# A gated recurrence of 2048 steps: blocks without an inner loop, narrow closing products, a different split of the products around the second half

## The chip, the cores and the metric

The kernel runs on one core of a Trainium2 chip. The core has a matrix engine (TensorE, PE in the profile, with its weight loads as PEld), a vector engine (VectorE, DVE), a scalar engine for activations (ScalarE, ACT), GpSimd (POOL) and SyncE (SP), which here only issues DMAs. The engines run side by side and wait for one another through semaphores. The metric is the device time of one execution in microseconds (us); lower is better.

## The reference, cut to what matters

The input x has the shape (2, 2048, 512): two sequences (B = 2) of 2048 steps (T) with 512 features (D). A first layer is a Haar transform whose bands are all multiplied by one gate, so that it reduces to a factor per feature; then x goes through a gated recurrence:

```python
def step(h, xs):
    xzt, xrt, xht = xs
    z = jax.nn.sigmoid(xzt + h @ U_z + vz)
    r = jax.nn.sigmoid(xrt + h @ U_r + vr)
    hh = jnp.tanh(xht + r * h @ U + vh)
    h_new = (1.0 - z) * h + z * hh
    return (h_new, h_new)
...
_, out_t = jax.lax.scan(step, h0, xs)
return x + out_t            # x is already the output of the first layer
```

xzt, xrt and xht are the products of the step's input with W_z, W_r and W; vz, vr and vh do not depend on the step. Each step needs the state h of the step before, so the 2048 steps stand one behind the other, and each has three 512x512 products with only two columns (the two sequences).

## The kernel before, in words

The state is stored with features on the 128 partitions: 4 chunks (K) of 2 columns, 8 columns in all (S). It is split into two halves of 4 columns (HS), written "first" and "second" half below. To keep precision with 16-bit operands, U is stored as a high and a low part (PARTS = 2), and the vectors that multiply it as a high and a low part too. One product tile is a pair of a weight load and a matmul of one part of one 128x128 block of U; each of r, z and h needs 4 x 4 x 2 = 32 of them, 96 in a step. A matmul streams 48 columns (WIDE): the operand's columns, with two of three that are only fill, repeated until 48 are full. A total on VectorE (line 530, "total") then adds the addends of each column, among them the projected input, which ScalarE has put into the same bank before ("seed", lines 363 and 365).

The order inside a step, by engine:

- TensorE (`staggered`, lines 285 to 305, and lines 313 to 316): the r products wait for the first half of the state (semaphore hs0), do all 8 that read it for output half 0, then 6 for output half 1 (`ahead` = 3 pairs), then wait for the second half of the state (hs1), finish output half 0 (r0_mm) and then output half 1 (r1_mm). Then 32 z products (z_mm). Then h in the same manner from r times h, waiting for rh0, and after 8 + 4 products for rh1; it ends with h0_mm and h1_mm.
- VectorE (`step`, line 533): the two r totals; for each half the high part (line 543) and the low part (a scan, line 538) of (1 + tanh) times h; the z total; the first h total; two products with z_keep (563, 564); the second h total; then the new state's parts: high part of the first half (573), low part of the kept state (568), low part of the first half (scan, 538, releases hs0), the same two for the second half (releases hs1), and last the state itself (587, 589).
- ScalarE (`steps`, line 386): a tanh behind each total (line 380), a copy of the last state into the history (399), three seeds for the next step, and z_keep and z_mul (406, 407).

Outside the steps the work is staged in 32 blocks of 64 steps. While a block runs, the inputs of the next are projected: 12 groups (GM), each with 4 fp32 products on TensorE (line 250), one behind each of 4 steps, two copies with a bias on ScalarE (`store_projection`, line 383) and one load of the next weights by SyncE. So each engine's block consists of 4 "turn" steps (TURN), written out, and an inner loop of 12 rounds of 5 steps (BODY). In the turn steps VectorE also makes the output of the block before (`make_out`, line 593, behind the first and second step) and the input of the next (`make_y`, line 497, behind the third and fourth), and ScalarE copies and stores. In the last step of each round of 5 ScalarE stores a projection: its first half ahead of the r tanhs, its second half behind the history copy.

Of the kernel before, what the change touches and what calls it, by code (L numbers as in the profile page):

```python
# [13 lines left out]
P = 128  # L14
# [5 lines left out]
def gru_kernel(nc, x, cond, W1, b1, W2, b2, W_z, U_z, C_z, b_z, W_r, U_r, C_r, b_r, W, U, C, b, out):  # L20
# [29 lines left out]
    with ExitStack() as ctx:  # L50
# [164 lines left out]
        def _(pe):  # L215
# [57 lines left out]
            def tile_product(bank, m, g, gm, k, parts, first):  # L273

                n = ADDENDS[g] - 1
                at = k // HC * n * PITCH + k % HC * B * STEP
                runs = parts[:, at:at + n * PITCH].rearrange("p (a c) -> p a c", c=PITCH)[:, :, 0:RUN]
                moving = runs.unsqueeze(1).broadcast_to([P, WIDE // (n * RUN), n, RUN])
                for part in range(PARTS):
                    last = nc.tensor.matmul(bank[:, SLOT * m:SLOT * m + WIDE].rearrange("p (r a c) -> p r a c", a=n, c=RUN),  # L280
                                            u_part[:, g, part, k, gm * P:(gm + 1) * P], moving,
                                            start=first and part == 0, stop=False, skip_group_check=True)
                return last

            def staggered(banks, g, parts, src, name, t1):


                def product(mh, m, k):
                    return tile_product(banks[mh], m, g, mh * HC + m, k, parts, k == 0 and m == 0)

                first, second = ([(m, k) for m in range(HC) for k in range(kh * HC, (kh + 1) * HC)] for kh in range(2))
                ahead = 3 if g == R else 2

                pe.wait_ge(s[src + "0"], t1)
                for m, k in first:
                    product(0, m, k)
                for m, k in first[:ahead]:
                    product(1, m, k)
                pe.wait_ge(s[src + "1"], t1)
                for m, k in second:  # L300
                    last = product(0, m, k)
                last.then_inc(s[name + "0_mm"], 1)
                for m, k in first[ahead:] + second:
                    last = product(1, m, k)
                last.then_inc(s[name + "1_mm"], 1)

            def steps(t0, count, proj=None, turn=None):
                for u in range(count):
# [4 lines left out]
                    for m in range(K):  # L313
                        for k in range(K):
                            last = tile_product(ps_z, m, Z, m, k, h_part, k == 0 and m == 0)
                    last.then_inc(s["z_mm"], 1)
# [32 lines left out]
        def _(act):  # L349
# [36 lines left out]
            def steps(t0, count, ring, turn=None, proj=None):  # L386

                for u in range(count):
# [28 lines left out]
                    if turn is not None and u == 3:  # L417
                        put_out(turn)
# [222 lines left out]
```

## Time and profile before

| | |
|---|---|
| median of 3 runs | 6746.29 us (6745.73 to 6750.2) |
| the profiled execution | 6750.98 us, of which the span of the profile is 6748.3 us |
| granted TensorE clock over the span | 0.996 of full speed |
| busy share of the span | PE 88%, PEld 83%, DVE 75%, ACT 52%, POOL 0% |
| share of the chain that ended last | PE 69%, DVE 27%, issue 3% |

How to read it: "busy" counts the time in which an engine executes at least one instruction; matmuls overlap, so that a busy PE may still have room. The chain is the line of work, followed back from the last instruction, in which each piece waited for the one before; "issue" is time in which an engine waited for nothing that the profile shows. A time of one instruction in a row contains its latency: on VectorE and ScalarE the next instruction usually starts some 0.1 us before the one before has ended.

### The profile page before, as it was taken

The numbers are of one execution on the slowest core, as the hardware profiler recorded it, in microseconds if no ns is written. First come the engines' busy times: TensorE is split into PE (matmuls) and PEld (weight loads), VectorE is DVE, ScalarE is ACT, GpSimd is POOL, SyncE is SP. The second block draws the span as 40 slices with busy tenths as digits, with TensorE's granted clock in tenths as the row PEclk, the third lists the DMA queues.
The fourth block names the chain that finished last, engine by engine and source line by source line (L and its number), as shares of the span: only waits on it lengthen the run. The fifth ranks groups of instructions, "written<-read, shape, count | busy, mean of one in ns | idle before, by whom it ended". The sixth has DMA issues, their size and how long they took to land.

```text
span 6748.3 us, 483417 instructions
## 1 busy us (share of the span) xinstructions
PE 5970.5 (88%) x200232; PEld 5568.9 (83%) x200232; DVE 5039.8 (75%) x37041; ACT 3502.0 (52%) x23403; POOL 3.9 (0%) x20
## 2 busy tenths in 40 slices
PE   8888888888888888888888888888888888888888
PEld 7888888888888888888888888888888888888887
DVE  5777777777777777777777777777777777777777
ACT  3555555555555555555555555555555555555555
POOL 0000000000000000000000000000000000000000
PEclk8999999999999999999999999999999999999999
DMA  2000000000000000000000000000000000000000
GB/s 82 19 19 16 19 17 19 17 19 16 19 17 19 17 17 17 19 19 16 17 19 19 17 19 16 19 17 19 17 19 16 19 17 19 17 17 19 17 19 17
DMA packets 80315, 129.97 MB, mean 19 GB/s; under 512 B 12336, under 2 KB 18480, under 8 KB 80304
## 3 DMA queue, kind: packets, MB, share of 16 engines
q1 hardware_dynamic: 80304, 129.81, 5.6%
q8 instruction: 8, 0.13, 0.0%
q14 instruction: 3, 0.02, 0.0%
HBM read 20.46 MB, written 8.65 MB: 4 GB/s over the span
## 4 chain that ended last, share of the span: by engine, by line
PE 69%; DVE 27%; issue 3%; ACT 0%; DVEq 0%; SPq 0%; DMA 0%
PE pair_r L280 28%; PE ps_z L280 23%; PE pair_h L280 17%; DVE pair_h L530 8%; DVE h_part L563 5%; DVE h_part L538 5%; DVE h_part L573 3%; DVE h_part L568 3%; DVE keep L564 2%; DVE rh_part L538 0%; DVE rh_part L543 0%; DVE pair_r L530 0%; PE ps_z L238 0%; ACT r_scan L380 0%; DMA u_raw<-in_L_cond_U 0%
## 5 line engine op out<-in xcount | busy, mean ns | idle before, releaser
L280 PEld LDWEIGHTS pair_r<-h_part,u_part 128*128 128x128 f16 x65536 | 1772.7, 96 | 1084.5 <-DVE h_part L538 1080.4
L280 PE MATMUL pair_r<-h_part,u_part 128*128 128x48 f16 x65536 | 1991.5, 183 | 732.7 <-DVE h_part L538 721.2
L280 PE MATMUL pair_h<-rh_part,u_part 128*128 128x48 f16 x65536 | 2000.7, 184 | 19.4
L280 PE MATMUL ps_z<-h_part,u_part 128*128 128x48 f16 x65536 | 1961.9, 183 | 0.0
L280 PEld LDWEIGHTS pair_h<-rh_part,u_part 128*128 128x128 f16 x65536 | 1783.2, 96 | 66.5 <-DVE rh_part L538 27.2
L280 PEld LDWEIGHTS ps_z<-h_part,u_part 128*128 128x128 f16 x65536 | 1782.4, 96 | 0.0
L380 ACT ACTIVATE r_scan<-pair_r 128x4 f32<-128x4 f32 x4096 | 683.5, 176 | 2009.9 <-DVE pair_r L530 1894.8
L530 DVE TENSOR_REDUCE pair_h<-pair_h 128x4 f32<-128x12 f32 x4096 | 722.0, 176 | 698.2 <-PE pair_h L280 698.2
L530 DVE TENSOR_REDUCE pair_r<-pair_r 128x4 f32<-128x20 f32 x4096 | 723.3, 186 | 598.6 <-PE pair_r L280 500.6
L380 ACT ACTIVATE th_z<-ps_z 128x8 f32<-128x8 f32 x2048 | 364.0, 178 | 950.0 <-DVE ps_z L530 950.0
L538 DVE TENSOR_TENSOR_SCAN rh_part<-r_scan,rh_part 128x12 f16<-128x12 f32 x4096 | 748.0, 183 | 140.5
L538 DVE TENSOR_TENSOR_SCAN h_part<-n_scan,h_part 128x12 f16<-128x12 f32 x4096 | 749.6, 183 | 69.8
L380 ACT ACTIVATE n_scan<-pair_h 128x4 f32<-128x4 f32 x4096 | 722.2, 176 | 102.9 <-DVE pair_h L530 0.4
L250 PE MATMUL ps_p<-y_next,w_stage 128*128 128x128 f32 x3072 | 718.1, 316 | 0.0
L543 DVE SCALAR_TENSOR_TENSOR rh_part<-r_scan 128x4 f16<-128x4 f32 x4096 | 657.7, 161 | 68.9 <-ACT r_scan L380 60.3
L573 DVE TENSOR_TENSOR h_part<-n_scan 128x4 f16<-128x4 f32 x4096 | 686.1, 168 | 0.1
L250 PEld LDWEIGHTS ps_p<-y_next,w_stage 128*128 128x128 f32 x3072 | 458.2, 188 | 0.0
L399 ACT ACTIVATE hist<-r_scan 128x8 f32 x2048 | 445.3, 217 | 0.8
L530 DVE TENSOR_REDUCE ps_z<-ps_z 128x8 f32<-128x40 f32 x2048 | 416.6, 203 | 0.5 <-PE ps_z L280 0.5
L407 ACT ACTIVATE n_scan<-th_z 128x8 f32<-128x8 f32 x2048 | 401.7, 196 | 0.0
L589 DVE TENSOR_TENSOR r_scan<-keep,zn 128x8 f32<-128x8 f32 x2048 | 348.5, 170 | 70.5
L406 ACT ACTIVATE z_keep<-th_z 128x8 f32<-128x8 f32 x2048 | 394.0, 192 | 0.0
(72 smaller groups left out, 3034.9 us busy)
## 6 DMA issues: line engine op xcount, KB each, us to landing
w_stage<-w_in SPq DMA_DIRECT2D x384, 256.0 KB, 2.3
x_tok<-in_x SPq DMA_DIRECT2D x68, 128.0 KB, 2.6
out_dram<-o_tok SPq DMA_DIRECT2D x66, 128.0 KB, 2.3
mlp_w<-in_L_cond_W SPq DMA_DIRECT2D x2, 1024.0 KB, 6.8
u_raw<-in_L_cond_U_r SPq DMA_DIRECT2D x1, 1024.0 KB, 5.9
u_raw<-in_L_cond_U_z SPq DMA_DIRECT2D x1, 1024.0 KB, 8.2
u_raw<-in_L_cond_U SPq DMA_DIRECT2D x1, 1024.0 KB, 10.8
w_in<-in_L_cond_W_r SPq DMA_DIRECT2D x4, 256.0 KB, 9.6
```

The source lines that it names most:

```text
L250: return nc.tensor.matmul(bank[:, col:col + P], weight[:, k, :], y_next[:, k * B:(k + 1) * B, :].rearrange("p b t -> p (b t)"), start=(k = ...
L280: last = nc.tensor.matmul(bank[:, SLOT * m:SLOT * m + WIDE].rearrange("p (r a c) -> p r a c", a=n, c=RUN), u_part[:, g, part, k, gm * P:(g ...
L380: A(to, bank[:, SUM:SUM + n], ACT.Tanh, scale=scale_reg[g]).then_inc(s[done], 1)
L399: A(hist[:, :, bass.ds(prv, 1)], h_cur.unsqueeze(2), ACT.Copy)
L406: A(z_keep[:, :], th_z[:, :], ACT.Copy, scale=-0.5, bias=0.5).then_inc(s["z_keep"], 1)
L407: A(z_mul, th_z[:, :], ACT.Copy, scale=H_SCALE / 2, bias=H_SCALE / 2)
L530: return V.tensor_reduce(bank[:, SUM:SUM + m * B].rearrange("p (m b) -> p m b", b=B), cols(bank, g, 0, m).rearrange("p m a b -> p m b a"), ...
L538: V.tensor_tensor_scan(part_of(parts, count, hf, hi + 1), factors[:, half[hf]].rearrange("p s c -> p (s c)"), part_of(parts, count, hf, hi ...
L543: V.scalar_tensor_tensor(place(rh_part, PARTS, hf, 0), r_scan[:, half[hf], 1], 1.0, h_cur[:, half[hf]], ALU.add, ALU.mult).then_inc(s[f"rh ...
L563: V.tensor_tensor(keep_place(0), by_half(z_keep[:, :]), by_half(h_cur), ALU.mult)
L573: V.tensor_tensor(place(h_part, 2 * PARTS, hf, NEW), z_mul[:, half[hf]], n_scan[:, half[hf], 1], ALU.mult).then_inc(s[f"nhi{hf}"], 1)
L589: V.tensor_tensor(h_cur, keep[:, :], zn[:, :], ALU.add).then_inc(s["h_ok"], 1)
```

## The change

Four things are changed.

1. VectorE and ScalarE have no inner loop any more: all 64 steps of a block are written out, and only the loop over the 32 blocks is left. TensorE and SyncE keep their inner loops.
2. The last product of each total streams only what the total reads: 24 columns for r and z, 12 for h, in place of 48.
3. `ahead` now counts single products, and is 5 for r and 3 for h, where it was 3 and 2 pairs (6 and 4 products).
4. The side work of the blocks has moved. On VectorE the outputs and inputs (`make_out`, `make_y`) stand between the z total and the first h total of the block's steps 1 to 4 (counted from 0), not behind steps 0 to 3. On ScalarE the step that stores a projection stores both halves behind the r tanhs, seeds r behind z_mul, and copies the history behind the z seed.

```diff
-            def tile_product(bank, m, g, gm, k, parts, first):
+            def tile(bank, m, g, gm, k, part, parts, first=False, closing=False):
                 n = ADDENDS[g] - 1
                 at = k // HC * n * PITCH + k % HC * B * STEP
-                runs = parts[:, at:at + n * PITCH].rearrange("p (a c) -> p a c", c=PITCH)[:, :, 0:RUN]
-                moving = runs.unsqueeze(1).broadcast_to([P, WIDE // (n * RUN), n, RUN])
...
+                repeats, run = (1, B * STEP) if closing else (WIDE // (n * RUN), RUN)
+                runs = parts[:, at:at + n * PITCH].rearrange("p (a c) -> p a c", c=PITCH)[:, :, 0:run]
...
-                ahead = 3 if g == R else 2
+                first, second = ([(m, k, part) for m in range(HC) for k in range(kh * HC, (kh + 1) * HC) for part in range(PARTS)]
+                                 for kh in range(2))
+                ahead = 5 if g == R else 3
...
+                product(0, first, opens=True)
+                product(1, first[:ahead], opens=True)
                 pe.wait_ge(s[src + "1"], t1)
+                product(0, second, closes=True).then_inc(s[name + "0_mm"], 1)
+                product(1, first[ahead:] + second, closes=True).then_inc(s[name + "1_mm"], 1)
```

On ScalarE (`storing` is true in the fifth step of each round of five):

```diff
-                    A(hist[:, :, bass.ds(prv, 1)], h_cur.unsqueeze(2), ACT.Copy)
-                    if proj is not None and u == K:
-                        store_projection(proj[0], proj[1], 1).then_inc(s["xp_ok"], 1)
+                    if storing:
+                        store_projection(i, other, 0)
+                        store_projection(i, other, 1).then_inc(s["xp_ok"], 1)
+                    else:
+                        keep_state()
                     tanh(th_z[:, :], ps_z, Z, S, "z_sum", t1, "z_th")
-                    seed(pair_r, R, nxt)
+                    if not storing:
+                        seed(pair_r, R, nxt)
...
+                    if storing:
+                        act.wait_ge(s["xp_ok"], act.snap(done + (i + 1)))
+                        keep_state()
                     tanh(n_scan[:, half[1], 1], ps_h[1], H, HS, "h1_sum", t1, "h1_th")
...
-                steps(act.snap(n * TB), TURN, act.snap((n % 2) * TB), act.snap(n + 1))
-                with act.Fori(0, GM) as i:
-                    steps(act.snap(n * TB + i * BODY + TURN), BODY, act.snap((n % 2) * TB + i * BODY + TURN),
-                          proj=(i, other, act.snap(n * GM + i)))
+                steps(act.snap(n * TB), act.snap((n % 2) * TB), other, act.snap(n + 1), act.snap(n * GM))
```

On VectorE:

```diff
                 total(ps_z, Z, K, "z_sum")
+                work()
                 dve.wait_ge(s["h0_mm"], t1)
...
-                steps(dve.snap(n * TB), TURN, turn=(other, n, dve.snap(n + 2)))
-                with dve.Fori(0, GM) as i:
-                    steps(dve.snap(n * TB + i * BODY + TURN), BODY)
+                work = {1: lambda: make_out(0, other), 2: lambda: make_out(1, other),
+                        3: lambda: make_y(0, nb, n), 4: lambda: make_y(1, nb, n)}
+                for u in range(TB):
+                    step(dve.snap(n * TB + (u + 1)), work.get(u, lambda: None))
```

TensorE's order for r and for h in one step, before (the r products write pair_r, the h products pair_h; the last figure is the columns that one matmul writes):

```order
L280 MATMUL pair_r<-h_part,u_part 128x48 [waits s_hs0]
L280 MATMUL pair_r<-h_part,u_part 128x48 x13
L280 MATMUL pair_r<-h_part,u_part 128x48 [waits s_hs1]
L280 MATMUL pair_r<-h_part,u_part 128x48 x17
L280 MATMUL ps_z<-h_part,u_part 128x48 x32
```

and now:

```order
L281 MATMUL pair_r<-h_part,u_part 128x48 [waits s_hs0]
L281 MATMUL pair_r<-h_part,u_part 128x48 x12
L281 MATMUL pair_r<-h_part,u_part 128x48 [waits s_hs1]
L281 MATMUL pair_r<-h_part,u_part 128x48 x6
L281 MATMUL pair_r<-h_part,u_part 128x4x6
L281 MATMUL pair_r<-h_part,u_part 128x48 x10
L281 MATMUL pair_r<-h_part,u_part 128x4x6
L281 MATMUL ps_z<-h_part,u_part 128x48 x31
L281 MATMUL ps_z<-h_part,u_part 128x4x6
```

The wait for the second half of the state stands one product earlier, so 51 products are behind it up to the last z product, where 50 were.

ScalarE's order in a step that stores a projection, before (xp is the projected input, hist the history; the store of the first half stands ahead of these rows):

```order
L380 ACTIVATE r_scan<-pair_r 128x4 [waits s_r1_sum]
L399 ISA
L399 ACTIVATE hist<-r_scan 128x8
L383 ISA
L383 ACTIVATE xp<-ps_p,v_bias 128x64
L380 ACTIVATE th_z<-ps_z 128x8 [waits s_z_sum]
L365 ISA
L365 ACTIVATE pair_r<-xp 128x2x2x2
L406 ACTIVATE z_keep<-th_z 128x8 [waits s_z_th]
L407 ACTIVATE n_scan<-th_z 128x8
L380 ACTIVATE n_scan<-pair_h 128x4 [waits s_h0_sum]
```

and now (12 rows, up to the same place and on to the moved history copy):

```order
L383 ISA
L383 ACTIVATE xp<-ps_p,v_bias 128x64
L380 ACTIVATE th_z<-ps_z 128x8 [waits s_z_sum]
L412 ACTIVATE z_keep<-th_z 128x8 [waits s_z_th]
L413 ACTIVATE n_scan<-th_z 128x8
L365 ISA
L365 ACTIVATE pair_r<-xp 128x2x2x2
L380 ACTIVATE n_scan<-pair_h 128x4 [waits s_h0_sum]
L363 ISA
L363 ACTIVATE ps_z<-xp 128x4x2
L419 ISA
L399 ISA [waits s_xp_ok]
```

The seed of r and the history copy have moved from ahead of z_keep to ahead of the two h tanhs.

VectorE's order around a block's second step before (the make_out of line 593 stands between the old state and the next r total):

```order
L587 TENSOR_TENSOR zn<-n_scan 128x8
L589 TENSOR_TENSOR r_scan<-keep,zn 128x8 [waits s_zn_ok]
L593 ISA
L593 SCALAR_TENSOR_TENSOR oT<-hist,y_cur 128x256
```

and now, where it stands behind the z total:

```order
L536 TENSOR_REDUCE ps_z<-ps_z 128x8 [waits s_z_mm]
L600 ISA
L600 SCALAR_TENSOR_TENSOR oT<-hist,y_cur 128x256
L536 TENSOR_REDUCE pair_h<-pair_h 128x4 [waits s_h0_mm]
L570 TENSOR_TENSOR h_part<-z_keep,r_scan 128x2x4 [waits s_z_keep]
```

VectorE's whole program grows from 209 such rows to 1196, ScalarE's from 163 to 1036, since each of the 64 steps stands in it once.

## Rows read from the trace of the kernel before

**Rows 1.** The chain of one plain step, in order of time: start us, us, what.

```profile
3015.55 0.97 PE pair_r L280 x32
3016.52 0.80 PE ps_z L280 x32
...
3018.76 0.55 PE pair_r L280 x15
```

**Rows 2.** Timeline of the same step: start us, us, engine, line, operation, out<-in.

```profile
3017.36 0.21 DVE L530 TENSOR_REDUCE ps_z<-ps_z 128x8 f32<-128x40 f32 x1
3017.60 0.18 ACT L380 ACTIVATE th_z<-ps_z 128x8 f32<-128x8 f32 x1 [0.50 <-DVE ps_z L530]
...
3017.90 0.18 DVE L530 TENSOR_REDUCE pair_h<-pair_h 128x4 f32<-128x12 f32 x1 [0.33 <-PE pair_h L280]
...
3018.06 0.18 DVE L563 TENSOR_TENSOR h_part<-z_keep,r_scan 128x8 f16<-128x8 f32 x1
...
3018.22 0.17 DVE L530 TENSOR_REDUCE pair_h<-pair_h 128x4 f32<-128x12 f32 x1
3018.32 0.17 DVE L573 TENSOR_TENSOR h_part<-n_scan 128x4 f16<-128x4 f32 x1
...
3018.43 0.17 ACT L380 ACTIVATE n_scan<-pair_h 128x4 f32<-128x4 f32 x1
3018.52 0.18 DVE L538 TENSOR_TENSOR_SCAN h_part<-n_scan,h_part 128x12 f16<-128x12 f32 x1
...
3018.84 0.18 DVE L538 TENSOR_TENSOR_SCAN h_part<-n_scan,h_part 128x12 f16<-128x12 f32 x1
```

**Rows 3.** VectorE's timeline over the next round: states, and two r totals.

```profile
3019.13 0.17 DVE L589 TENSOR_TENSOR r_scan<-keep,zn 128x8 f32<-128x8 f32 x1
3019.52 0.44 DVE L530 TENSOR_REDUCE pair_r<-pair_r 128x4 f32<-128x20 f32 x2 [0.23 <-PE pair_r L280]
...
3022.38 0.17 DVE L589 TENSOR_TENSOR r_scan<-keep,zn 128x8 f32<-128x8 f32 x1
3022.93 0.27 DVE L530 TENSOR_REDUCE pair_r<-pair_r 128x4 f32<-128x20 f32 x2 [0.39 <-PE pair_r L280]
...
3025.73 0.17 DVE L589 TENSOR_TENSOR r_scan<-keep,zn 128x8 f32<-128x8 f32 x1
...
3035.39 0.17 DVE L589 TENSOR_TENSOR r_scan<-keep,zn 128x8 f32<-128x8 f32 x1
```

**Rows 4.** One block, state to state: window: us, busy us (instructions) by engine.

```profile
2992.88:3201.15 208.27, 184.88 (x6257) 172.41 (x6254) 156.60 (x1157) 109.16 (x731) 0.00 (x0) 1.00 0.05 18
```

**Rows 5.** VectorE's timeline: first r total of the block; a make_out and what follows.

```profile
2993.53 0.27 DVE L530 TENSOR_REDUCE pair_r<-pair_r 128x4 f32<-128x20 f32 x2 [0.47 <-PE pair_r L280]
...
2996.51 0.42 DVE L593 SCALAR_TENSOR_TENSOR oT<-hist,y_cur 128x256 f32<-128x256 f32 x1
2996.86 0.32 DVE L530 TENSOR_REDUCE pair_r<-pair_r 128x4 f32<-128x20 f32 x2
```

**Rows 6.** ScalarE's timeline in a step that stores a projection.

```profile
3020.09 0.22 ACT L399 ACTIVATE hist<-r_scan 128x8 f32 x1
3020.26 0.32 ACT L383 ACTIVATE xp<-ps_p,v_bias 128x64 f32 x1
```

**Rows 7.** DMA queues from 60 to 105 us: queue, kind: packets, MB, share.

```profile
q8 instruction: 6, 0.10, 0.9%
q14 instruction: 3, 0.02, 0.1%
```

**Rows 8.** The page, part 6: a small transfer, KB, median us from issue to landing.

```profile
x_tok<-in_x SPq DMA_DIRECT2D x68, 128.0 KB, 2.6
```

**Rows 9.** DMA queues from 200 to 6700 us: the only queue with packets.

```profile
q1 hardware_dynamic: 63920, 114.59, 5.0%
```

**Rows 10.** ScalarE's timeline in the first block's third step.

```profile
85.99 0.18 ACT L380 ACTIVATE n_scan<-pair_h 128x4 f32<-128x4 f32 x1
86.39 0.18 ACT L363 ACTIVATE ps_z<-xp 128x8 f32 x1 [0.23 <-issue]
```

More of the change, by code:

```diff
@@ new lines, in tile, with product @@
+                to = bank[:, SLOT * m + WIDE - repeats * n * RUN:SLOT * m + WIDE].rearrange("p (r a c) -> p r a c", a=n, c=RUN)
+                return nc.tensor.matmul(to[:, :, :, 0:run], u_part[:, g, part, k, gm * P:(gm + 1) * P],
+                                        runs.unsqueeze(1).broadcast_to([P, repeats, n, run]),
+                                        start=first, stop=False, skip_group_check=True)
+            def staggered(banks, g, parts, src, name, t1):
+                first, second = ([(m, k, part) for m in range(HC) for k in range(kh * HC, (kh + 1) * HC) for part in range(PARTS)]
+                                 for kh in range(2))
+                ahead = 5 if g == R else 3
+                def product(mh, tiles, opens=False, closes=False):
+                    for n, (m, k, part) in enumerate(tiles):
+                        last = tile(banks[mh], m, g, mh * HC + m, k, part, parts, opens and n == 0, closes and n == len(tiles) - 1)
+                    return last
@@ L305, in staggered, with update_gate @@
-                last.then_inc(s[name + "1_mm"], 1)
+                product(0, second, closes=True).then_inc(s[name + "0_mm"], 1)
+                product(1, first[ahead:] + second, closes=True).then_inc(s[name + "1_mm"], 1)
+            def update_gate():
+                tiles = [(m, k, part) for m in range(K) for k in range(K) for part in range(PARTS)]
+                for n, (m, k, part) in enumerate(tiles):
+                    last = tile(ps_z, m, Z, m, k, part, h_part, n == 0, n == len(tiles) - 1)
+                last.then_inc(s["z_mm"], 1)
@@ L312, in steps @@
                     staggered(ps_r, R, h_part, "hs", "r", t1)
[L313 to L316, printed above, removed]
+                    update_gate()
                     staggered(ps_h, H, rh_part, "rh", "h", t1)
@@ L531, in total, with step @@
                                        cols(bank, g, 0, m).rearrange("p m a b -> p m b a"), AX_X, ALU.add).then_inc(s[done], 1)
-            def step(t1):
+            def step(t1, work):
                 def low(parts, count, hi, hf, factors, done):
@@ L594, in make_out @@
                                        y_cur[:, half[part], :], ALU.mult, ALU.add).then_inc(s["o_sum"], 1)
[L596 to L611 removed]
+            with dve.Fori(0, NB) as n:
+                other, nb = dve.snap(((n + 1) % 2) * TB), dve.snap(n + 2)
+                work = {1: lambda: make_out(0, other), 2: lambda: make_out(1, other),
+                        3: lambda: make_y(0, nb, n), 4: lambda: make_y(1, nb, n)}
+                for u in range(TB):
+                    step(dve.snap(n * TB + (u + 1)), work.get(u, lambda: None))
             dve.wait_ge(s["copied"], 1)
```

47 lines of the change are left out of this document (11 added, 36 removed).

## The prediction

> **What bounds the kernel now.** I read the page's chain first: 69% on TensorE, 27% on VectorE, ScalarE nowhere (the table above). Then the chain and the timeline of one plain step, one that neither stores a projection nor starts a round; the reader should see a ring that closes after 3.21 us (3018.76 less 3015.55) [rows 1]. TensorE starts r when the first half's scan has landed, and runs r and z without a gap, 25 ns a product (0.80 us for 32) [rows 1]. The z total starts 1.81 us after r did; then ScalarE's tanh at 3017.60, its seed of r and z_keep, line 563 at 3018.06 as z_keep has ended, the second h total at 3018.22, the first half's scan at 3018.52, ended 3018.70, and 0.06 later TensorE starts r again [rows 1, 2]. The chain names PE for h, but h is not what the first half waits for longest: line 573 at 3018.32 starts 0.10 behind the second h total, VectorE's ordinary spacing [rows 2]. So the ring goes through z, by ScalarE's three steps, though the chain hides them.
>
> A second ring runs nearly as tight, through the second half: second h total 3018.22, tanh 3018.43, line 573, scan at 3018.84, ended 3019.02, seen by TensorE some 0.055 later at 3019.075 [rows 2]. TensorE asks for it with its 15th product, 14 x 0.025 = 0.35 us after 3018.76, a little less for the first pair: 3019.105 [rows 1]. The second half thus has 0.03 us to spare.
>
> The third view is the sequence of states over a round of five. From 3019.13 to 3035.39 it takes 16.26 us; the step that stores takes 3.25, the step behind the inner loop's branch 3.35 [rows 3]. In that step the first r total starts 0.55 us after the state, against 0.39 in the step before (3019.52 after 3019.13): VectorE's branch costs 0.16 there [rows 3]. A block takes 208.27 us [rows 4].
>
> **The products (parts 2 and 3).** Ring one: the last z product streams 24 columns instead of 48, at 2.4 GHz (granted clock 1.00 [rows 4]) 10 ns less; h0 comes up to 40 ns earlier (one product of 25, 36 columns of 15), of which line 573 can use only what lies between 0.10 and the closest spacing on that engine, about 0.08: 0.02. Together up to 27 ns a step. Ring two: the wait stands one product earlier, so one more product lies between it and z. Before, from the 15th load at 3015.895 to the z total 3017.36 it was 1.465; now 1.465 + 0.025 - 0.010 = 1.48. From the z total to the second half's arrival is 3019.075 - 3017.36 = 1.715 [rows 1, 2]. The sum is 3.195; restarting may take some ns, so I take 3.1975. That is longer than ring one's 3.185, so ring two becomes the bound: TensorE, which today never waits for hs1, will stand for it some 0.02 us. The gain is 0.0125 us a step, not 0.027. Bounds: 0 (the spare was less than I read, or the restart costs 15 ns) to 0.027.
>
> The Trainium skill (TensorE: Matmul & The Clock Gate, Single matmul latency) gives (398 + N) / 2.4 ns for an isolated matmul at full clock. For 48 columns that is an estimate of 186 ns, and 10 and 15 ns less for 24 and 12 columns, the same as what I take from the clock; the sum does not change by it.
>
> **The inner loops (part 1, gain).** With no branch on VectorE and ScalarE the top step's surplus of 0.15 goes; so does that of the step behind it, about 0.03 (16.26 less 3.25, 3.35 and twice 3.21 leaves 3.24), in which it runs off. What is late next is ring two, as in every step. TensorE's own inner branch stays; it stands ahead of its wait for the first half, where TensorE stands idle in every step, and costs nothing. The block's own branch stays on both engines: its first r total starts 0.65 after the state that opens the block, 0.26 more than a plain one; I keep 0.25 [rows 4, 5].
>
> **The moved side work (part 4).** make_out and make_y take VectorE's issue for 0.35 (2996.86 less 2996.51), just where the next r total is due; what that costs today is in the 208.27. Now they stand in the gap between z total and first h total, 0.54 us in a plain step (3017.90 less 3017.36), some 0.06 less with h0 earlier; z total and side work occupy 0.13 + 0.35 of it [rows 2, 5]. It fits or just misses; 0.01 for each of the four. In the storing step the two stores of 0.32 start behind the second r tanh and end some 0.1 us before the z total's tanh is due, no cost [rows 6]. But the seed of r (0.11 of ScalarE's time) now stands ahead of the first h tanh and the history copy (0.22, spacing 0.14) ahead of the second. In a plain step the second h tanh has no room: its total's end is its start. I work out +0.06 on the first half and +0.08 to +0.11 on the second, which ring two passes on in full; the spared seed ahead of z_keep returns at most 0.02. I take 0.10, against 0.04 today. Bounds 0.04 to 0.14.
>
> **Sum without instruction fetch.** A block: 64 x 3.1975 = 204.64, storing 12 x 0.10 = 1.20, side work 0.04, branch 0.25: 206.13, against 208.27: 2.14 less, 68.5 in 32 blocks. From the profiled execution's 6751.0 (span 6748.3 and 2.7 around it) that gives 6682.5; the median lies 4.7 lower, 6678.
>
> **Instruction fetch (part 1, cost).** VectorE executes at least 1157 instructions in a block [rows 4]. Before, its whole program had 209 rows in order, most of them run again and again; now 1196. Between 60 and 105 us, when the code is walked for the first time, nine packets of instructions arrive [rows 7]; from 200 to 6700 us the only queue with packets is that of the data [rows 9]. So all loops of before, TensorE's 9 written-out steps of 192 loads and products among them, stay in the engines; nothing tells whether 1200 VectorE instructions would. By the Trainium skill (Runtime: NRT & Kernel Launch, Instruction fetch mechanics) they don't: 32 KiB or 512 instructions on most engines, 2048 on TensorE, and a taken branch to a target outside the window forces a fetch before execution can go on. The trace of before can't show that branch; it agrees so far as the walk is fetched once. The page also says that kernels prefer to be unrolled fully, since a branch breaks the sequential prefetch. It names no price.
>
> As a mechanism of this kernel: at the end of each block both engines jump back over their whole block, 31 times; they do it side by side, ScalarE earlier, so it counts once, and only 0.2 us of VectorE's time there is spare. Price from below: a packet alone, 0.1% of 16 engines' 45 us over three packets, 0.2 to 0.3 us [rows 7]; hidden, it is nothing. From above: a small transfer from issue to landing, 2.6 us [rows 8]; two in a row, 5. I take 1.3 us, half of that, the data itself being little, and 1.1 net: 31 x 1.1 = 34. The second cost is passing from one piece of code to the next. In the first block ScalarE stopped between 85.99 and 86.39, where 0.10 is usual: 0.30 lost with nothing to wait for [rows 10]. If fetching does that, it returns 8 or 9 times a block; at other times of the walk nothing like it is seen, and ScalarE's idle 0.50 before the z tanh hides some. Bounds 0 to 31 us (8 times a block, six in ten of them outside ScalarE's idle stretches, 0.2 of the 0.3 passed on: 8 x 0.6 x 0.2 x 32); I take 12. Forecast: 6678 + 34 + 12 = 6724.
>
> **Rivals.**
> - Fetching costs more than everything gains (slower). Place: VectorE's jump at the block's end; price: 2.6 us each or two fetches in a row, and the pauses in full. 6678 + 31 x 2.6 + 31 = 6790; the range ends where a jump costs 3.3. It decides from 2.14 us a block for jump and pauses together. For it: the size of the code, the pause [rows 10], and no engine with spare time at that place. Against: the instruction packets are few and short for what they carry [rows 7].
> - Fetching is hidden. Only the 68.5 us remain: 6678; with ring one instead of ring two as the bound, 0.01 x 2048 = 20 less, 6658. Against: a jump can't be fetched in sequence.
> - The products give nothing: the spare of hs1 was smaller than 0.03, and the earlier wait eats what the narrow tile gives. 64 x 0.0125 x 32 = 26 are missing from the forecast: 6750, no change.
>
> **How the numbers follow.** Forecast 0.42, its own range 6695 to 6750; costly fetch 0.31; hidden fetch 0.15; products give nothing 0.12. The range takes in the bounds of the fetch: 6660 to 6810. About 0.2% (13 us) is what can be told from no change: faster is below 6733, slower above 6760. Faster: 0.34 of the forecast, all 0.15, 0.05 of the last: 0.54. Slower: 0.30 and 0.02 of the last: 0.32. The rest, 0.14, is the same.
>
> **What would show it.** States in plain steps 3.195 to 3.20 us apart, and TensorE's second r load of the step waiting for VectorE's line of the second half. No step in a round at 3.35; the storing one at about 3.30. The first r total 0.5 us or less behind the side work's steps' states. Instruction packets in every block on the queue that has three now, and at the block's head an idle VectorE with no releaser of some 1.3 us; if that gap is over 2 us the sum turns, and if the queue stays silent the fetch term is wrong as a whole. Wrong too: a lower granted clock, or an idle TensorE ahead of h.

## The result, and the profile after

The changed kernel takes 6805.63 us in the median of 4 runs (6804.32 to 6808.25), against 6747.57 before (6745.73 to 6750.20). The ratio is 1.0086, 95% interval 1.0069 to 1.0104: slower. The forecast was 6724, and the first rival had 6790 and more.

The page of the changed kernel. Part 1 gives busy us, share of the span and instructions of each engine, part 2 the granted clock in 40 slices, part 3 the DMA queues.

```profile
span 6806.3 us, 480953 instructions
...
PE 5944.1 (87%) x200232; PEld 5586.3 (82%) x200232; DVE 5132.2 (75%) x37041; ACT 3275.6 (48%) x23403; POOL 3.9 (0%) x20
...
q14 instruction: 732, 6.00, 0.3%
q8 instruction: 8, 0.13, 0.0%
```

The work is the same (200232 matmuls), the engines are no busier, and the span is 58 us longer. The queue that brought three packets of instructions in the first 105 us of the kernel before, and none afterwards [rows 7, 9], now brings 732 over the run. VectorE's and ScalarE's code no longer stays in the engines.

The waits of the changed kernel (engine and line, waited for what: us in total, times, longest):

```profile
DVE pair_r L536 <- issue: 89.7, 31, 3.1
...
DVE ps_z L536 <- issue: 38.1, 31, 1.4
```

"issue" is idle time with no releaser, and both happen 31 times, once for each jump from a block's end to its start. These two rows alone hold 128 us. The timeline of one such place, first VectorE and TensorE in the block's first step, then into the second:

```profile
3225.52 0.17 DVE L596 TENSOR_TENSOR r_scan<-keep,zn 128x8 f32<-128x8 f32 x1
...
3225.97 0.95 PE L281 MATMUL ps_z<-h_part,u_part 128*128 128x48 f16 x32
3228.62 0.27 DVE L536 TENSOR_REDUCE pair_r<-pair_r 128x4 f32<-128x20 f32 x2 [2.93 <-issue]
...
3229.50 1.00 PE L281 MATMUL pair_h<-rh_part,u_part 128*128 128x48 f16 x32 [2.58 <-DVE rh_part L544]
...
3230.93 0.21 DVE L536 TENSOR_REDUCE ps_z<-ps_z 128x8 f32<-128x40 f32 x1 [1.21 <-issue]
...
3232.37 1.43 PE L281 MATMUL pair_r<-h_part,u_part 128*128 128x48 f16 x32 [0.92 <-DVE h_part L544]
```

VectorE jumps behind the state of 3225.52. The r total that stood 0.65 behind the state before [rows 4, 5] comes 3.10 behind it. Six instructions later VectorE stops again, for 1.21 us, ahead of the z total, whose products were done at 3226.92. Meanwhile TensorE has nothing to do for 2.58 us. And then the last row: the 32 r products of the next step take 1.43 us, where [rows 1] has 0.97. The windows show why (each: us, busy us by engine, then the granted clock, DMA share and GB/s; they are, to 0.2 us, the block's first step, the second, the third, and the rest):

```profile
3225.32:3232.56 7.24, 3.74 (x105) 3.25 (x102) 2.33 (x19) 1.48 (x11) 0.00 (x0) 0.84 0.02 6
3232.56:3237.06 4.50, 3.94 (x101) 3.84 (x99) 2.88 (x20) 1.80 (x12) 0.00 (x0) 0.50 0.35 117
3237.06:3240.36 3.30, 3.17 (x109) 2.93 (x107) 2.74 (x20) 1.79 (x13) 0.00 (x0) 0.99 0.00 0
3240.36:3435.74 195.38, 173.26 (x5957) 162.96 (x5953) 151.53 (x1101) 97.03 (x697) 0.00 (x0) 1.00 0.05 17
```

When does the clock fall? The same figures for TensorE's idle stretch, for the 0.78 us behind it, and from there to the second step's first product:

```profile
3226.92:3229.50 2.58, 0.00 (x0) 0.00 (x1) 0.68 (x5) 0.47 (x3) 0.00 (x0) 1.00 0.02 6
3229.50:3230.28 0.78, 0.78 (x31) 0.78 (x31) 0.19 (x2) 0.00 (x0) 0.00 (x0) 1.00 0.00 0
3230.28:3232.37 2.09, 1.17 (x13) 0.78 (x9) 0.96 (x9) 1.00 (x8) 0.00 (x0) 0.50 0.01 4
```

TensorE's granted clock falls to 0.50, that is 1.2 GHz, 0.78 us after the idle stretch has ended and before the shorter gap of 0.92 us, and stays there until 3237.11, so that the whole second step runs at it. Over 31 blocks the three steps take 7.22, 4.32 and 3.37 us in the mean, 5.32 more than three plain ones. Before they took 3.44, 3.32 and 3.27. So the head of a block costs 4.89 us more than before; the other 61 steps save 2.91 (198.24 to 195.33). The block is 1.98 longer, from 208.26 (208.27 in the block of [rows 4]) to 210.24: 31 x 1.98 = 61, less the 3 that the first block, entered without a jump, gains.

Everywhere else the change does what it should. Three states of the changed kernel, of which the first pair encloses a step with a small pause and the second a plain one:

```profile
3381.27 0.17 DVE L596 TENSOR_TENSOR r_scan<-keep,zn 128x8 f32<-128x8 f32 x1
...
3384.53 0.17 DVE L596 TENSOR_TENSOR r_scan<-keep,zn 128x8 f32<-128x8 f32 x1
...
3387.72 0.17 DVE L596 TENSOR_TENSOR r_scan<-keep,zn 128x8 f32<-128x8 f32 x1
```

A plain step is 3.197 in the median, where [rows 3] had steps of 3.21; no step of a round takes 3.35 any more; and the storing step takes 3.19.

### The profile page after: what moved, and what is told of

The parts are those of the page before. It is cut to its first block, busy times and chain, and to the rows that moved or that the text cites. A ratio compares the mean times of both kernels' runs of the same rounds, so it can differ in the third digit from the quotient of the medians.

```text
span 6806.3 us, 480953 instructions
## 1 busy us (share of the span) xinstructions
PE 5944.1 (87%) x200232; PEld 5586.3 (82%) x200232; DVE 5132.2 (75%) x37041; ACT 3275.6 (48%) x23403; POOL 3.9 (0%) x20
## 4 chain that ended last, share of the span: by engine, by line
DVE 48%; PE 32%; ACT 11%; issue 8%; DMA 0%; SPq 0%; DVEq 0%
PE pair_r L281 30%; DVE rh_part L544 11%; DVE rh_part L549 7%; DVE ps_z L536 6%; DVE pair_r L536 5%; DVE h_part L570 5%; DVE h_part L544 4%; ACT z_keep L412 4%; ACT pair_r L365 4%; DVE pair_h L536 3%; ACT th_z L380 3%; DVE h_part L575 2%; DVE h_part L580 2%; DVE keep L571 2%; PE ps_z L281 1%
## 5 line engine op out<-in xcount | busy, mean ns | idle before, releaser
L281 PEld LDWEIGHTS pair_r<-h_part,u_part 128*128 128x128 f16 x65536 | 1820.5, 96 | 1108.7 <-DVE h_part L544 1103.5
L281 PE MATMUL pair_r<-h_part,u_part 128*128 128x48 f16 (+1 forms) x65536 | 2019.5, 184 | 757.5 <-DVE h_part L544 749.5
L281 PE MATMUL pair_h<-rh_part,u_part 128*128 128x48 f16 (+1 forms) x65536 | 1972.0, 184 | 78.8 <-DVE rh_part L544 78.8
L281 PE MATMUL ps_z<-h_part,u_part 128*128 128x48 f16 (+1 forms) x65536 | 1955.4, 183 | 0.0
L281 PEld LDWEIGHTS pair_h<-rh_part,u_part 128*128 128x128 f16 x65536 | 1815.1, 96 | 83.0 <-DVE rh_part L544 81.8
L380 ACT ACTIVATE r_scan<-pair_r 128x4 f32<-128x4 f32 x4096 | 718.1, 176 | 2287.6 <-DVE pair_r L536 2095.3
L536 DVE TENSOR_REDUCE pair_r<-pair_r 128x4 f32<-128x20 f32 x4096 | 763.8, 187 | 656.8 <-PE pair_r L281 395.7
L380 ACT ACTIVATE n_scan<-pair_h 128x4 f32<-128x4 f32 x4096 | 703.6, 172 | 173.2 <-DVE pair_h L536 18.6
L570 DVE TENSOR_TENSOR h_part<-z_keep,r_scan 128x8 f16<-128x8 f32 x2048 | 367.3, 179 | 105.1 <-ACT z_keep L412 25.0
```

Source lines behind the costliest of these rows:

```text
L281: return nc.tensor.matmul(to[:, :, :, 0:run], u_part[:, g, part, k, gm * P:(gm + 1) * P], runs.unsqueeze(1).broadcast_to([P, repeats, n, r ...
L380: A(to, bank[:, SUM:SUM + n], ACT.Tanh, scale=scale_reg[g]).then_inc(s[done], 1)
L536: return V.tensor_reduce(bank[:, SUM:SUM + m * B].rearrange("p (m b) -> p m b", b=B), cols(bank, g, 0, m).rearrange("p m a b -> p m b a"), ...
L570: V.tensor_tensor(keep_place(0), by_half(z_keep[:, :]), by_half(h_cur), ALU.mult)
```

## The experiments

Every run stands beside runs of the kernel before on the same chip, and the ratios are to those. Twelve kernels were run.

**Is it the fetch? The jump named ahead.** The changed kernel with this edit on both engines:

```diff
-            with dve.Fori(0, NB) as n:
+            with nc.Fori(0, NB, engines=[mybir.EngineType.DVE], hint_back_edge=True) as n:
-            with act.Fori(0, NB) as n:
+            with nc.Fori(0, NB, engines=[mybir.EngineType.Activation], hint_back_edge=True) as n:
```

> The changed kernel with one instruction more at the head of VectorE's and of ScalarE's block loop, which names the jump at the block's end ahead of time (as TensorE's block loop has it in both kernels). Theory A: the 5.3 us that the block's first steps take over a plain step are all a consequence of fetching code behind the jump (2.85 us until the first instruction, 1.2 us until the second piece, the rest from the clock that falls meanwhile). If the jump's target is fetched early, the first piece's wait goes; if the second piece is fetched by then too, the head falls to some 0.3 us: 6806 - 31 x 5.0 = 6651. If only the first wait goes, about 6806 - 31 x 3.5 = 6697. Theory B: the wait has another cause than the fetch (the jump itself, or a semaphore): the time stays at 6806 within 5.

Measured: 6644.58 us (6644.01 to 6647.63), ratio 0.9850 (0.9834 to 0.9867). VectorE's timeline at the same place of the same block:

```profile
3148.89 0.17 DVE L596 TENSOR_TENSOR r_scan<-keep,zn 128x8 f32<-128x8 f32 x1
3149.68 0.27 DVE L536 TENSOR_REDUCE pair_r<-pair_r 128x4 f32<-128x20 f32 x2 [0.62 <-PE pair_r L281]
...
3150.70 0.19 DVE L536 TENSOR_REDUCE ps_z<-ps_z 128x8 f32<-128x40 f32 x1
...
3152.51 0.17 DVE L596 TENSOR_TENSOR r_scan<-keep,zn 128x8 f32<-128x8 f32 x1
```

The r total now stands 0.79 behind the state and the second stop is gone; the step takes 3.62 and the next one 3.2, at full clock. One instruction at the head of each loop is worth 161 us (6805.63 to 6644.58). The heads have 151 of it: the three steps take 10.04 us in the mean in place of 14.91. Some 8 more come from the rest of the block, where two pauses at the borders of pieces of code (below) no longer fall on a busy moment. The code is fetched as before (639 packets over the run), only in time. Theory B falls. The program is otherwise the same, so this run also says what the change is worth without its fetches: 6747.1 less 6644.6, 102.5 us.

**Where does the clock fall from? Work in the idle stretch.** In the block's first step only, between z and h:

```diff
                     update_gate()
+                    if turn is not None and u == 0:
+                        for _ in range(16):
+                            nc.tensor.matmul(ps_p[:, P:4 * P], u_part[:, 0, 0, 0, 0:P], u_part[:, 0, 0, 0, 0:3 * P],
+                                             start=True, stop=True, skip_group_check=True)
```

> The changed kernel with 16 products of 384 columns, written to columns that nothing reads, between z and h of each block's first step, so that TensorE is busy (16 x 0.16 = 2.6 us at 2.4 GHz) where it now waits 2.6 us for VectorE. It changes nothing that VectorE waits for. Theory A: the lower clock in the block's second step (4.32 us where 3.20 is plain) comes from TensorE's idle time behind the jump. Then the granted clock stays at 1.0 and the second step takes 3.2 to 3.3: 31 x 1.1 = 34 us less, 6772, while the first step stays at 7.2. Theory B: the clock falls because the products are narrower or because of the core's total activity: no change of the second step, 6806 or more.

Measured: 6774.32 us (6770.50 to 6775.87), ratio 1.0039 (1.0025 to 1.0054). First and second step of the same block:

```profile
3211.14:3218.30 7.16, 5.66 (x120) 4.22 (x116) 2.23 (x19) 1.47 (x11) 0.00 (x0) 1.00 0.03 10
3218.30:3221.50 3.20, 2.58 (x101) 2.49 (x100) 2.78 (x20) 1.70 (x12) 0.00 (x0) 1.00 0.45 155
```

The clock stays at 1.00, the first step stays as long, and the second takes 3.20 in place of 4.50. Work that nobody reads saves 31 us. So the fall of the clock is a consequence of TensorE's idle time, and a cost of its own, on top of the wait. Of the 5.3 us of a head, 1.0 to 1.3 are this (31 us over 31 blocks; 1.26 by the means of the three steps).

**What is the second stop? The head at the start of a piece of code.** The changed kernel, the jump not named ahead, but the loop's first instruction placed:

```diff
-            with dve.Fori(0, NB) as n:
+            with nc.Fori(0, NB, engines=[mybir.EngineType.DVE], head_slot={mybir.EngineType.DVE: 0}) as n:
```

and the same on ScalarE.

> The changed kernel with the first instruction of each block loop placed at the start of a piece of code, where it stands some 60 instructions into one. The first wait behind the jump (2.8 us) stays, since the jump is not named ahead. Theory A: the second wait (1.2 us before the z total, 8 instructions on) is the arrival of the next piece, which the loop's head reaches too soon; with the head at a piece's start it goes, as there are then more than 100 instructions to it: 31 x 1.2 = 37 less, 6769, perhaps some more as the clock falls for less time. Theory B: the second wait follows every jump wherever it lands: 6806.

Measured: 6746.08 us (6743.78 to 6750.22), ratio 1.0003 (0.9993 to 1.0012). VectorE:

```profile
3196.07 0.17 DVE L596 TENSOR_TENSOR r_scan<-keep,zn 128x8 f32<-128x8 f32 x1
3199.20 0.27 DVE L536 TENSOR_REDUCE pair_r<-pair_r 128x4 f32<-128x20 f32 x2 [2.96 <-issue]
...
3200.21 0.19 DVE L536 TENSOR_REDUCE ps_z<-ps_z 128x8 f32<-128x40 f32 x1
```

The first stop is unchanged (2.96), the second is gone. The packets of instructions say the same. In the changed kernel's trace five of them start in the 7 us behind each of VectorE's 31 jumps. Three of the five start some 0.95, 3.45 and 6.0 us behind it, one after the other, and belong to VectorE: in the run below in which ScalarE's jump finds its target (m = 2) they are the only ones. VectorE goes on 2.8 us behind the jump, 1.8 after the start of the first, and ends its second stop some 1.7 after the start of the second. With the head placed, the third packet is not there. How far into its piece the head lay before isn't recorded. Only seven VectorE instructions, a register instruction among them, run between the jump and the second stop, so the head lay near the end of what the first fetch brought, and the 60 instructions of the expectation are not shown.

The first step takes 6.25 in the mean and the second 3.74, and the clock is low for less of the second:

```profile
3202.30:3206.00 3.70, 3.08 (x108) 2.99 (x107) 2.80 (x21) 1.84 (x12) 0.00 (x0) 0.90 0.37 122
```

That is this window, the second step, at 0.90 where the changed kernel has 0.50. The change of place is worth 60 us, where 37 were expected for the stop. By the means of the steps, the first is 0.98 shorter (30 us over 31 blocks), the second and third together 0.74 (23 us, most of it the clock), and the rest of the block 0.27 (8 us), since the border pauses lie elsewhere. It makes the changed kernel as fast as the one before, without a gain.

**Does ScalarE's jump count? The jump named ahead on VectorE alone.** Only the first pair of lines of the first experiment's edit.

> The changed kernel with the jump named ahead of time on VectorE alone. ScalarE's own wait behind its jump (branch at 3224.74, next instruction at 3227.36 in the block looked at, 2.5 us) is hidden behind VectorE's in the changed kernel. Without that cover ScalarE's first tanh, due some 0.58 us behind the state at 3225.3, would come at 3227.4, 1.5 us late: 6645 + 31 x 1.5 = 6691, and up to 30 more if TensorE's clock falls in that time. If ScalarE's jump costs nothing: 6645.

Measured: 6688.76 us (6688.21 to 6689.39), ratio 0.9915 (0.9898 to 0.9931), 44 above the run with both. ScalarE's and VectorE's rows behind the state of 3169.34:

```profile
3171.55 0.24 ACT L380 ACTIVATE r_scan<-pair_r 128x4 f32<-128x4 f32 x2 [2.67 <-issue]
```

```profile
3170.12 0.27 DVE L536 TENSOR_REDUCE pair_r<-pair_r 128x4 f32<-128x20 f32 x2 [0.62 <-PE pair_r L281]
3171.76 0.17 DVE L549 SCALAR_TENSOR_TENSOR rh_part<-r_scan 128x4 f16<-128x4 f32 x1 [1.37 <-ACT r_scan L380]
```

VectorE is in time and then waits 1.37 us for a tanh that ScalarE cannot start. In the changed kernel this wait was hidden behind VectorE's own: two engines' fetches count once, and mending one uncovers the other. TensorE's idle stretch is 1.1 to 1.5 us here, and the clock fell in 5 of the 31 blocks.

**How much code stays? Inner loops of other lengths.** The changed kernel with inner loops again on VectorE and ScalarE, of m rounds of five steps (m = 1, 2, 3); four steps are written out ahead of the loop, and the second part of the next input stands behind the fourth step. VectorE's part of the edit:

```diff
-                for u in range(TB):
-                    step(dve.snap(n * TB + (u + 1)), work.get(u, lambda: None))
+                for u in range(TURN):
+                    step(dve.snap(n * TB + (u + 1)), work.get(u, lambda: None))
+                make_y(1, nb, n)
+                with dve.Fori(0, GM // m) as j:
+                    for u in range(m * BODY):
+                        step(dve.snap(n * TB + j * (m * BODY) + (u + TURN + 1)))
```

> The changed kernel with an inner loop again on VectorE and ScalarE, but of 4 turns of 15 steps in place of 12 turns of 5 (19 steps written out, about 350 VectorE instructions a block); the second part of the next block's input stands behind the fourth step again. Theory A: so much code stays in the engine, no packet of instructions arrives in the blocks, and a block costs 64 x 3.197 + 4 x 0.18 for the inner jumps + 0.3 for the block's own jump = 205.6 us: 6747 - 2.7 x 32 = 6662. Theory B: the code that stays is less than 350 instructions; then each jump back costs some 3 us and the time is over 6800.

> The same with 6 turns of 10 steps: 14 steps written out, about 255 VectorE instructions a block, where 19 steps (345) had to be fetched again at the block's end and 9 steps were not. If what stays is more than 255 instructions: 6 inner jumps a block less than with 12 turns, 32 x 6 x 0.15 = 29 less than that run, no packets of instructions in the blocks: about 6670. If it is less than 255: a head of 5.3 us a block again, 31 x 5 more, about 6825.

> The changed kernel with the inner loops of 12 turns of 5 steps back on VectorE and ScalarE; products and side work as changed (the second part of the next input stands behind the fourth step again). Theory A: nothing is fetched in the blocks, so against the run with the products alone (6714) only the side work is new: three of four pieces moved out of the way of the r total, 0.06 to 0.12 each, 32 x 0.3 = 10 less, and the storing step, 3.23 with the products alone and 3.19 written out, somewhere between, 0 to 384 x 0.04 = 15 less: 6690 to 6714. Theory B: if the moved side work were what made the changed kernel slow, this is above 6747.

Measured: m = 3: 6825.71 us, ratio 1.0120 (1.0103 to 1.0137). m = 2: 6832.30, ratio 1.0129 (1.0112 to 1.0146). m = 1: 6713.48, ratio 0.9955 (0.9939 to 0.9972). The queue of instructions from 200 to 6600 us, of m = 3 and of m = 2 (packets, MB, share); with m = 1 it is silent there:

```profile
q14 instruction: 300, 2.46, 0.1%
```

```profile
q14 instruction: 150, 1.23, 0.1%
```

With m = 3 and m = 2 the second of the two outcomes set down came about. The inner jumps, back over 10 or 15 steps, cost 0.23 us from branch to next instruction on VectorE, as they did over 5; but the block's own jump, over 14 or 19 written-out steps, costs 2.8, and the head takes the same 5.3 us as with all 64 written out. On ScalarE the jump back over 14 steps (some 225 instructions) still costs 0.2 us and over 19 steps 2.4. So a block stays whole only with 9 steps, some 170 VectorE instructions; from about 255 on the head is fetched again (183 and 278 with register and branch instructions, which take room too). The exact amount isn't settled by this: in the run with m = 3 an inner jump over some 270 VectorE instructions (287) found its target, so where the code lies, or how far the fetching has run ahead, must count too.

The run with m = 1 is also the one that isolates the moved side work: it is the next experiment's kernel with the side work moved, 6713.5 against 6714.3. It gives nothing. The three turn steps gain, and the storing step takes 3.257 with its numbers in registers, against 3.233.

**The products, and the two rings.** Three kernels, each the one before with a part of the edit on the products: both parts; the narrow last product alone (`ahead` 6 and 4 single products, as before); and the earlier wait alone (all products 48 wide).

> The kernel before with the two changes of the products alone (narrow last product, wait one product earlier); all loops as before. By the two rings of the prediction a step gets 0.0125 us shorter (3.21 to 3.1975): 6747 - 0.0125 x 2048 = 6721. If only the first ring counted: 0.027 a step, 6692. If the earlier wait eats it: 6747.

> The kernel before with the narrow last products alone; the waits stay behind 6 and 4 products. By the prediction's second ring this is better than both changes together: nothing is added to that ring and 0.010 taken away, so the first ring is left as the bound at 3.185: 6747 - 0.025 x 2048 = 6696, some 18 below the run with both (6714). If the second ring is not what bounds (rival: the earlier wait helps because r's first total comes earlier), this run is slower than 6714, at 6722 or more.

> The kernel before with the waits one product earlier (5 and 3) and all products 48 wide. By the second ring: 1.465 + 0.025 + 1.715 = 3.205 to 3.208, against 3.21 before: 6747 - 0.004 x 2048 = 6739, and at the step behind the inner jump some 0.03 less, as in the run with both: 12 x 32 x 0.03 = 12, so 6727. If the narrow products do nothing: 6714.

Measured: both 6714.28 us, ratio 0.9954 (0.9937 to 0.9971); narrow alone 6700.73, ratio 0.9932 (0.9916 to 0.9949); the earlier wait alone 6734.78, ratio 0.9984 (0.9974 to 0.9993). States over two plain steps, of both, and of narrow alone:

```profile
2994.57 0.17 DVE L589 TENSOR_TENSOR r_scan<-keep,zn 128x8 f32<-128x8 f32 x1
...
3000.97 0.17 DVE L589 TENSOR_TENSOR r_scan<-keep,zn 128x8 f32<-128x8 f32 x1
```

```profile
2988.70 0.17 DVE L589 TENSOR_TENSOR r_scan<-keep,zn 128x8 f32<-128x8 f32 x1
...
2995.06 0.17 DVE L589 TENSOR_TENSOR r_scan<-keep,zn 128x8 f32<-128x8 f32 x1
```

A plain step takes 3.20, 3.18 and, with the earlier wait alone, 3.207; the two rings gave 3.1975, 3.185 and 3.205 to 3.208. The earlier wait, put on top of the narrow product, costs 0.014 to 0.020 us in a plain step, 14 us in all. It takes some of it back in the step behind an inner jump (3.20 against 3.22), which the written-out kernel doesn't have. In the runs with the earlier wait TensorE's load that waits for the second half starts 0.053 us behind that half's scan, the latency of that semaphore: it does stand for it, as the second ring says. In the kernel before, the load that asked for it started 0.077 behind the scan in the median: 0.024 were to spare. The wait ahead of h was moved together with that of r in every run (in the runs with the earlier wait its load stands some 0.013 longer), so what each of the two costs isn't shown.

**A version that beats both.** The changed kernel, the jump named ahead on both engines, the waits back at 6 and 4 products:

```diff
-                ahead = 5 if g == R else 3
+                ahead = 6 if g == R else 4
```

> The changed kernel with the jump named ahead of time on both engines, and the waits back behind 6 and 4 products (as before), the last products narrow. It adds the same term as the pair of runs on the kernel before: if the second ring bounds, 6645 - 0.010 x 2048 = 6625; if not, 6645 or more.

Measured: 6621.72 us (6618.81 to 6624.75), ratio 0.9816 (0.9800 to 0.9833): 124 us faster than before and 184 faster than the changed kernel. Plain steps take 3.18, the block's first 3.62.

What is left at the block's head there was the last question:

> The fastest so far (jump named ahead, waits behind 6 and 4 products, narrow last products, 6622) with the loop's first instruction at the start of a piece too. What is left at its block's head is 3.61 against 3.18, 0.43. If a part of that is the place of the head, up to 31 x 0.2 = 6 less; if it is only the named jump itself (0.45 us from branch to next instruction, against 0.23 for one that stays): 6622.

Measured: 6632.70 us (6632.29 to 6634.72), ratio 0.9835 (0.9818 to 0.9851), 11 slower than without the placing. The head's step is the same 3.61, so what is left there is the named jump itself (0.45 us from branch to next instruction). What got longer are two steps in the middle of each block, 3.32 and 3.27 in place of 3.18. In the first of them ScalarE pauses for 0.28 us ahead of its seed of z, which pushes the second h tanh; what lengthens the second isn't shown. The likely cause is that placing the head shifts every later border between pieces of code.

## Why the prediction was wrong, point by point

**The rings: right.** "Ring two becomes the bound", 3.1975 a step: measured 3.197 in the changed kernel. The gain was put at 26 us and is 33 (6747.1 to 6714.3). The plain steps give 0.007 and 0.014, about what was said; the surplus is the step behind the inner jump, 3.20 in place of 3.24. The rival in which the products give nothing falls. The bound of 0.027 for the first ring was reached by the narrow product alone, 0.027 and 0.028 in the two plain steps of a round.

**The inner loops and the sum without fetch: right in sign, too small.** "2.14 less" a block. The run with the jump named ahead has blocks of 205.10 us, 3.16 less. The storing step is more than the whole difference: "I take 0.10" more than a plain step, 12 times; it takes 0.005 less. Against it stands the block's own jump, 0.43 in place of 0.25. The seed of r did push the first h tanh back by 0.07, as worked out, but the history copy did not push the second: there the queued instructions of ScalarE started 0.05 to 0.15 us apart, on the whole closer than the spacing that I had carried over from a stretch in which it waits.

**The moved side work: right.** It "fits or just misses": the steps that hold it take 3.20 to 3.21 in the run with the jump named ahead.

**Instruction fetch: the step that failed.** "I take 1.3 us ... and 1.1 net: 31 x 1.1 = 34." That a jump over the whole block has to be fetched for was right, and so was its place. Its price was not: the head of a block costs 5.32 us over plain steps, 5.1 over the 0.25 already in the sum, 31 x 5.1 = 157 us. Three terms make it up. The first stop is 2.8 us from branch to next instruction, where I halved the 2.6 of a small transfer from issue to landing [rows 8]; the whole row would have been the nearer reading. That row is of 128 KB, and the page's 256 KB transfers land after 2.3 us, so the data set little of the time, and halving it for a shorter transfer had no ground. The second stop, 1.2 us, came from the loop's head lying near the end of a piece of code, so that the next piece was due six instructions later and was asked for only 2.5 us behind the first; I had a second fetch in the rival's bound, not in the sum. The third, 1.0 to 1.3 us, is TensorE's clock, and was nowhere in the text but as a thing that would prove it wrong. I treated TensorE as something that waits for free. Here one gap of 2.4 to 2.7 us took the second step to half clock, in all 31 blocks. The second, shorter gap isn't needed for it: in 28 of them the clock had fallen before that gap began, and with the head placed there is no second gap and the clock falls all the same. The Trainium skill (TensorE: Matmul & The Clock Gate, "🎯 Why this matters for your kernels") warns of long idle gaps between bursts of matmuls, behind which the clock is back at its lower level; the trace agrees.

That a jump to code which has left the engine is fetched for before it goes on, as the Trainium skill has it (Runtime: NRT & Kernel Launch, Instruction fetch mechanics), the runs bear out. The window of 512 instructions that the section gives for most engines they neither confirm nor refute: VectorE's head was gone with 278 instructions, register and branch instructions counted, while an inner head 287 back was there.

The terms add up. 6678, less 34 for the larger gain of the rest (102.5 against 68.5), plus 161 for what naming the jump ahead gives back, is 6805; 46 had been set aside for those 161.

**The pauses between pieces: right.** 12 us were set aside. Outside the head two places in each block lengthen a step: VectorE's in the step from 3381.27, 0.05 us, and one on ScalarE ahead of the seed of r, which makes its step 3.47; together 0.33 a block, 10 us. ScalarE's row, with the idle time that has no releaser:

```profile
3408.58 0.18 ACT L380 ACTIVATE th_z<-ps_z 128x8 f32<-128x8 f32 x1 [0.50 <-DVE ps_z L536]
3408.97 0.18 ACT L365 ACTIVATE pair_r<-xp 128x8 f32 x1 [0.21 <-issue]
```

It is the pause of [rows 10], and it comes at five places of each block on ScalarE, each 0.28 us longer than the usual spacing. Four of them by kind, in total us, times, longest:

```profile
ACT pair_r L365 <- issue: 7.0, 32, 0.2
ACT ps_z L363 <- issue: 6.6, 32, 0.2
ACT hist L399 <- issue: 6.5, 32, 0.2
ACT pair_h L365 <- issue: 6.5, 32, 0.2
```

The one ahead of ps_z stands in the block's third step, as in [rows 10], and is some 0.1 of the 3.37 that this step takes. The other borders, of some 20 in a block (639 packets in 31 blocks of the run with the jump named ahead), fall where the engine waits anyway. So the total was close, but not by the count behind it: fewer pauses reach the path, and one of them passes on 0.28 and not 0.2.

**The rivals.** The first one happened, at the upper end of its price: 6806 against 6790 to 6810. Its mechanism was right, but that the time fell inside is in part luck: a head cost 5.1 and not 2.6 to 3.3, its pauses 10 us and not 31, and the rest of the change gave 34 us more. Its deciding point, 2.14 us a block for jump and pauses, was 3.2 in truth, as the gain was larger, and the cost of 5.4 went well past it. It had 0.31; the trace of before had no row with the price, and I took the low end's neighbour as the likeliest. The rival of hidden fetching falls with the 5.1 us of a head.

## What to carry to other kernels

Before a loop is written out, count its instructions on each engine and ask where the jump at its end finds its target: the loop's gain per jump (here 0.15 us) is small beside one fetch on a path without slack (2.8 us, and what it triggers). If the loop is worth writing out, name the jump ahead on every engine that has one; one engine's fetch hides another's, and mending one alone shows it. Whatever makes TensorE wait for microseconds can cost its clock too, so the price of a wait on that path is the wait and the slow stretch behind it (gaps of 2.4 to 2.7 us did it in every block, gaps of 1.1 to 1.5 us in 5 of 31). And where two rings are within 1% of each other, a change that shortens one and lengthens the other must be worked out on both: here half of an edit was better than the whole.

## What the runs showed of the hardware that was not expected

- A jump to code that is no longer in the engine: 2.8 us from the end of the branch to the next instruction on VectorE, 2.4 on ScalarE; named ahead, 0.45 and 0.36; to code that is still there, 0.23 and 0.11 to 0.20.
- The packets of instructions for these two engines carry 8 KB each (6.00 MB in 732). Behind a far jump they come one after the other, 2.5 us apart on VectorE, and a head that lies near the end of a piece made VectorE stop a second time, 1.2 us.
- TensorE's granted clock fell to 0.50 once in each block, for most or all of the second step. It fell between 1.8 us before and 1.8 us after the end of an idle stretch of 2.4 to 2.7 us; with products that nobody reads in that stretch it did not.
- ScalarE, running code in sequence, pauses for 0.28 us at five fixed places of each block, with nothing to wait for; with the loop's head elsewhere in its piece they are other places.
- With 24 columns in place of 48 in the last z product, the z total starts 211 ns behind that product's start and not 220 (the product's own row, whose end is modelled, goes from 183 to 173 ns, for 12 columns to 168), with the same 25 ns from product to product.
